# Graph attention on one core: where layer 3's row and head 0's factors are spread, and the order around them

### Which function is being tuned?

```python
def gat_layer(x, mask, W, a_src, a_dst, bias, concat):   # layer 1: 4 heads of 128, layer 2: 1 head of 256
    xl = (x @ W).reshape(B, N, H, F)
    asrc = einsum('bnhf,hf->bnh', xl, a_src)
    adst = einsum('bnhf,hf->bnh', xl, a_dst)
    e = leaky_relu(asrc[:, :, None, :] + adst[:, None, :, :], 0.2)
    e = where(mask[..., None], e, -1e9)
    out = einsum('bsdh,bshf->bdhf', softmax(e, axis=1), xl)
    return out + bias
...
h = maximum(_layernorm(x), 0)                  # x: 16 graphs x 512 nodes x 256
x = x + gat_layer2(elu(gat_layer1(h)))         # layers 1 and 2, mask = adj or the diagonal
h = maximum(_layernorm(x), 0)
Wh = h @ W; e = leaky(s_i[:, :, None] + s_j[:, None, :])   # layer 3, mask = adj
return x + leaky(einsum('bij,bjf->bif', softmax(where(adj > 0, e, -9e15), axis=1), Wh))
```

### Which lines change?

Layer 3's row (but in the last step) no longer comes from TensorE: SyncE stores the relative scores to DRAM, one element of 4 bytes at a time, ordered by node, loads the row broadcast into `row3`, and ScalarE writes the low branch, `row3` times the slope, into the PSUM bank. Head 0's factors take the way of the other heads from step 3 on. VectorE finds layer 1's peak before it makes layer 3's exponents, and TensorE turns that peak before layer 2's projection. Layer 2's projection copies, its peak and its scores come earlier in the lists of ScalarE and VectorE, and the weights of head 0 come later, after layer 3's. The exponentials of heads 1 and 2 come earlier on ScalarE. Left out of the diff below are declarations and two renamed buffers.

```diff
@@ -120,19 +120,24 @@
 SUMS = Ring(sums_order)
 WHOLE = Ring(uses(("hn1", KC), ("elu0", 1), ("hn2", KC), ("elu1", 1), ("elu2", 1), ("elu3", 1)))
-FROM_DRAM = (1, 2, 3)
+FROM_DRAM_SINCE = (3, 1, 0, 0)
 def by_act(s, name):
-    return name in [f"q1_{h}" for h in FROM_DRAM if h > 1 or s.t > 0]
+    if name == "row3":
+        return not s.last
+    return name in [f"q1_{h}" for h in range(HEADS) if s.t >= FROM_DRAM_SINCE[h]]
 def rows_order(s):
     if s.t == 0:
         return uses(("peak1", 1), ("q1_0", 1), ("q1_1", 1), ("q1_2", 1), ("q1_3", 1))(s)
-    return uses(("peak3", 1), ("row3", 1), ("peak1", 1), ("q1_0", 1), ("peak2", 1), ("q2", 1),
+    if s.t < FROM_DRAM_SINCE[0]:
+        return uses(("peak3", 1), ("peak1", 1), ("q1_0", 1), ("row3", 1), ("peak2", 1), ("q2", 1),
+                    ("q1_1", 1), ("q1_2", 1), ("q1_3", 1))(s)
+    return uses(("peak3", 1), ("peak1", 1), ("row3", 1), ("peak2", 1), ("q1_0", 1), ("q2", 1),
                 ("q1_1", 1), ("q1_2", 1), ("q1_3", 1))(s)
@@ -223,9 +229,10 @@
         h2T = [sb(f"h2T_{i}", [P, HEADS, NODES], F32R) for i in range(2)]
         whole = [sb(f"whole{i}", [P, NODES]) for i in range(2)]
         rz2 = sb("rz2", [P, NC])
-        low_row = sb("low_row", [P, NODES])
-        reach_row = sb("reach_row", [P, len(FROM_DRAM), NODES])
-        reach_dram = nc.dram_tensor("reach_dram", (len(FROM_DRAM), P, NC), F32).ap()
+        row3 = sb("row3", [P, NODES])
+        reach_row = sb("reach_row", [P, HEADS, NODES])
+        reach_dram = nc.dram_tensor("reach_dram", (HEADS, P, NC), F32).ap()
+        rel3_dram = nc.dram_tensor("rel3_dram", (NC, P), F32).ap()
         low_col = sb("low_col", [P, NC])
         z3 = sb("z3", [P, NC])
         rz3 = sb("rz3", [P, NC])
@@ -345,19 +362,27 @@
                 if s.front and s.after:
                     sp.wait_ge(mask_made, s.front.n + 1)
                     sp.dma_start(adj_in[:], adj_v[s.after.n]).then_inc(adj_loaded, 16)
+                if s.tail and not s.last:
+                    n = s.tail.n
+                    sp.wait_ge(reach_made[2], n + 1)
+                    sp.wait_ge(row3_landed, n * 16)
+                    sp.dma_start(rel3_dram.rearrange("c p -> p c"), sc3.rel[:, :, 0], allow_slow_non_contiguous=True).then_inc(rel3_stored, 16)
+                    sp.wait_ge(rel3_stored, n * 16 + 16)
+                    sp.wait_ge(expo_made, n * NC)
+                    sp.wait_ge(rows_written, ROWS_ACT.before(s))
+                    sp.dma_start(row3[:], spread(rel3_dram.rearrange("(o c) p -> o (c p)", o=1))
+                                 ).then_inc(row3_landed, 16)
                 if s.front:
                     n = s.front.n
                     sp.wait_ge(reach_made[0], n + 1)
-                    for h in FROM_DRAM:
+                    for h in range(HEADS):
                         sp.wait_ge(row_landed[h], landings(s, h))
-                    sp.dma_start(reach_dram.rearrange("h p c -> p h c"), sc1.reach_by_head[:, FROM_DRAM[0]:, :]
-                                 ).then_inc(reach_stored, 16)
+                    sp.dma_start(reach_dram.rearrange("h p c -> p h c"), sc1.reach_by_head[:]).then_inc(reach_stored, 16)
                     sp.wait_ge(reach_stored, n * 16 + 16)
                     sp.wait_ge(rows_written, ROWS_ACT.before(s))
-                    for h in FROM_DRAM:
+                    for h in range(HEADS):
                         if by_act(s, f"q1_{h}"):
-                            i = h - FROM_DRAM[0]
-                            sp.dma_start(reach_row[:, i, :], spread(reach_dram[i:i + 1].rearrange("h p c -> h (p c)"))
+                            sp.dma_start(reach_row[:, h, :], spread(reach_dram[h:h + 1].rearrange("h p c -> h (p c)"))
                                          ).then_inc(row_landed[h], 16)
                 if s.late:
                     sp.wait_ge(out_made, s.late.n * 2 + 2)
@@ -559,9 +584,19 @@
                 use, k = ROWS.use(s, f"q1_{h}")
                 act.wait_ge(rows_free, use - 1)
                 act.wait_ge(row_landed[h], landings(s, h) + 16)
-                nc.scalar.activation(rows_b[k][:].rearrange("p (c n) -> p c n", c=NC),
-                                     reach_row[:, h - FROM_DRAM[0], :].rearrange("p (n c) -> p c n", c=NC),
-                                     ACT.Exp, scale=-FALL).then_inc(rows_written, 1)
+                nc.scalar.activation(by_chunk(rows_b[k][:]), by_node(reach_row[:, h, :]), ACT.Exp, scale=-FALL
+                                     ).then_inc(rows_written, 1)
+
+            def low_row(s):
+
+                use, k = ROWS.use(s, "row3")
+                if s.last:
+                    act.wait_ge(rows_full, ROWS_PE.use(s, "row3")[0] + 1)
+                    nc.scalar.activation(row3[:], rows_b[k][:], ACT.Copy, scale=SLOPE).then_inc(low_row_made, 1)
+                else:
+                    act.wait_ge(rows_free, use - 1)
+                    act.wait_ge(row3_landed, s.tail.n * 16 + 16)
+                    nc.scalar.activation(rows_b[k][:], row3[:], ACT.Copy, scale=SLOPE).then_inc(rows_written, 1)
             def proj1(s, c):
                 for g in range(2):
@@ -597,36 +632,35 @@
                     from_proj(s, "proj1", 1, xl1[:, 0, GROUP1[1]])
                     proj1(s, 1)
                     proj1(s, 2)
+                if s.front:
+                    proj1(s, 3)
+                if s.t == 0:
+                    normalise(s.after, 0, norm1, x_in[s.after.slot], range(NC // 2, NC))
+                if s.front:
+                    score_exps(s.front, 0, sc1, y1[:, :, :, HEAD_DIM])
+                if s.back:
+                    from_proj(s, "proj2", 0, xl2[:, 0, :])
                 if s.tail:
-                    use, b = ROWS.use(s, "row3")
-                    act.wait_ge(rows_full, ROWS_PE.use(s, "row3")[0] + 1)
-                    nc.scalar.activation(low_row[:], rows_b[b][:], ACT.Copy, scale=SLOPE).then_inc(low_row_made, 1)
-                if s.front:
-                    proj1(s, 3)
+                    low_row(s)
+                if s.back:
+                    from_proj(s, "proj2", 1, xl2[:, 1, :])
                 if s.tail and not s.last:
                     exps3(s, 0)
-                if s.t == 0:
-                    normalise(s.after, 0, norm1, x_in[s.after.slot], range(NC // 2, NC))
+                if s.back:
+                    from_proj(s, "proj2", 2, xl2[:, 2, :])
                 if s.tail and not s.last:
                     exps3(s, 1)
+                if s.back:
+                    from_proj(s, "proj2", 3, xl2[:, 3, :])
+                if s.tail and not s.last:
                     exps3(s, 2)
-                if s.back:
-                    from_proj(s, "proj2", 0, xl2[:, 0, :])
-                if s.front:
-                    score_exps(s.front, 0, sc1, y1[:, :, :, HEAD_DIM])
-                if s.tail and not s.last:
                     exps3(s, 3)
-                if s.back:
-                    from_proj(s, "proj2", 1, xl2[:, 1, :])
-                if s.back:
-                    from_proj(s, "proj2", 2, xl2[:, 2, :])
-                if s.back:
-                    from_proj(s, "proj2", 3, xl2[:, 3, :])
+                if s.front and by_act(s, "q1_0"):
+                    spread_exp(s, 0)
                 if s.t == 0:
                     take_w2_w3()
                     round_w2_w3()
-                if s.front:
-
+                if s.t == 0:
                     mask_turned(s, 0)
                     mask_turned(s, 1)
                 if s.last:
@@ -644,6 +678,8 @@
                 if s.late:
                     leaky_out(s.late, 0)
                 if s.front and s.back:
+                    mask_turned(s, 0)
+                    mask_turned(s, 1)
                     spread_exp(s, 1)
                 if s.late and s.t != BATCHES:
                     leaky_out(s.late, 1)
@@ -674,6 +710,7 @@
                 if s.front:
                     turned_whole(s, "elu0", 0, ACT.Identity, minus_one[:])
                 if s.front and s.back:
+                    elu_exp(1, SUMS.use(s, "head1", 1)[0])
                     normalise(s.back, 1, norm2, xb[s.back.third], range(NC // 2))
                 if s.back:
                     normalise(s.back, 1, norm2, xb[s.back.third], range(NC // 2, NC))
@@ -681,7 +718,8 @@
                     leaky_out(s.tail, 0)
                 if s.front:
                     turned_hi(s, "elu0", 0, h2T, 0)
-                    elu_exp(1, SUMS.use(s, "head1", 1)[0])
+                    if not s.back:
+                        elu_exp(1, SUMS.use(s, "head1", 1)[0])
                 if s.back:
                     for k in range(KC):
                         if s.t == BATCHES:
@@ -689,8 +727,11 @@
                         else:
                             turned_whole(s, "hn2", k, ACT.Relu, 0.0)
                             turned_hi(s, "hn2", k, norm2.T, k)
-                if s.front:
-                    elu_exp(2, SUMS.use(s, "head2", 1)[0])
```

(105 more changed lines are left out.)

### Where does the old version spend its time?

One profiled execution on the slowest core, in us unless ns is written; L12 is line 12 of the kernel. 1 busy time (PEld: TensorE's weight loads), 2 busy tenths in 40 slices (PEclk: granted clock), 3 DMA queues, 4 the chain that ended last, 5 costly groups with the idle time before them and its releaser, 6 DMA issues.

```text
span 856.3 us, 16845 instructions
## 1 busy us (share of the span) xinstructions
PE 828.3 (97%) x6171; PEld 782.6 (91%) x6171; DVE 663.9 (78%) x1769; ACT 560.0 (65%) x1213; POOL 354.7 (41%) x373
## 2 busy tenths in 40 slices
PE   8988979999999999999999999999999999999997
PEld 8887979999999999999999999999999999999986
DVE  5747788887878888787887878778787887878754
ACT  3635757668675766866576676657667666765733
POOL 1622533434444443444344354434435443443420
PEclk8998989999999999999999999999999999999999
DMA  6211120221311112120212212021121202001001
GB/s 228 50 50 62 51 62 2 60 77 51 87 27 62 50 63 74 51 87 20 69 50 56 81 51 86 8 83 50 51 87 50 78 15 83 25 2 62 1 26 50
DMA packets 40001, 48.77 MB, mean 57 GB/s; under 512 B 8032, under 2 KB 25328, under 8 KB 39920
## 3 DMA queue, kind: packets, MB, share of 16 engines
q1 hardware_dynamic: 39920, 47.69, 17.9%
HBM read 39.20 MB, written 8.49 MB: 56 GB/s over the span
## 4 chain that ended last, share of the span: by engine, by line
PE 69%; ACT 12%; DVE 8%; POOL 7%; issue 3%; DMA 0%; DVEq 0%; ACTq 0%
PE proj L1163 26%; PE sums L1197 22%; PE sums L1236 12%; POOL hT L415 4%; ACT hn L515 3%; ACT whole L485 3%; ACT hT L491 3%; PE rows L1180 3%; DVE elu L891 2%; ACT elu L521 2%; POOL rstd L396 2%; PE turn L1214 2%; PE turn L1285 1%; PE rows L1172 1%; PE turn L1149 1%
## 5 line engine op out<-in xcount | busy, mean ns | idle before, releaser
L867 DVE SCALAR_TENSOR_TENSOR prob<-rows,r,mask 128x512 f32<-128x512 f32 x320 | 223.8, 742 | 46.5 <-PE rows L1180 46.5
L1197 PE MATMUL sums<-y,prob 128*128 128x129 f32 x2048 | 249.3, 279 | 1.6 <-issue 1.1
L1197 PEld LDWEIGHTS sums<-y,prob 128*128 128x128 f32 x2048 | 241.5, 195 | 4.3 <-issue 1.8
L1163 PE MATMUL proj<-w,hT 128*128 128x264 f32 (+2 forms) x1152 | 158.8, 294 | 0.6 <-DVE w L739 0.6
L1163 PEld LDWEIGHTS proj<-w,hT 128*128 128x128 f32 x1152 | 147.8, 194 | 2.5 <-issue 0.6
L476 ACT COPY xl<-proj 128x258 f32<-128x258 f32 (+2 forms) x256 | 94.5, 374 | 77.1 <-PE proj L1163 74.0
L415 POOL TENSOR_TENSOR hT<-whole,hT 128x512 fp32r<-128x512 f32 x60 | 75.3, 1278 | 138.0 <-ACT hT L491 138.0
L415 POOL TENSOR_TENSOR h2T<-whole,h2T 128x512 fp32r<-128x512 f32 x64 | 82.2, 1284 | 109.2 <-ACT h2T L491 109.2
L1197 PE MATMUL sums<-xl,prob 128*128 128x257 f32 x512 | 113.8, 379 | 0.0
L1236 PE MATMUL sums<-xl,prob 128*128 128x256 f32 x480 | 110.4, 378 | 0.0
L1197 PEld LDWEIGHTS sums<-xl,prob 128*128 128x128 f32 x512 | 95.7, 190 | 13.5 <-DVE prob L867 0.2
(11 more groups left out here) (109 smaller groups left out, 1071.5 us busy)
## 6 DMA issues: line engine op xcount, KB each, us to landing
adj_in<-in_adj SPq DMA_DIRECT2D x16, 1024.0 KB, 5.2
reach_row<-reach_dram SPq DMA_DIRECT2D x47, 256.0 KB, 3.6
x_in<-in_x SPq DMA_DIRECT2D x16, 512.0 KB, 3.7
out_x<-o SPq DMA_DIRECT2D x15, 512.0 KB, 3.0
prob<-in_L_gnn_W SPq DMA_DIRECT2D x1, 512.0 KB, 4.8
xl<-in_L_gnn_W SPq DMA_DIRECT2D x1, 512.0 KB, 7.3
out_x<-prob SPq DMA_DIRECT2D x2, 256.0 KB, 2.2
xl<-in_L_gnn_W SPq DMA_DIRECT2D x1, 256.0 KB, 7.5
```

The costliest lines, as they stand in the source:

```text
L867: nc.vector.scalar_tensor_tensor(out=into[:, c, :], in0=rows_b[k][:], scalar=sc.r[:, c, i:i + 1], in1=mask[b.slot][:, c, :], op0=ALU.max, ...
L1163: last = nc.tensor.matmul(proj_b[b][:, 0:n], parts[a][:, k, c * P:(c + 1) * P], w[v][k], start=(k == 0 and a == 0 and v == 0), stop=(k == ...
L1197: last = nc.tensor.matmul(sums_b[k][:, j * n:(j + 1) * n], weight[:, c, d * P:(d + 1) * P], y(c), start=(c == 0), stop=(c == NC - 1))
```

### How long did it take before?

| what | value |
|---|---|
| median of three runs | 854.7 us |
| the profiled execution's own time | 858.05 us |
| its span in the trace | 856.3 us |
| TensorE busy (matmuls), share of the span | 828.3 us, 97% |
| VectorE / ScalarE / GpSimd busy | 663.9 / 560.0 / 354.7 us |
| mean granted TensorE clock | 0.984 |
| store of the heads' reach to DRAM, issue to landing, median | 2.5 us |
| load of one row of 256 KB, issue to landing, median | 3.6 us |
| load of a graph's adjacency, 1024 KB, issue to landing, median | 5.2 us |

### What happened to the run time?

Change in run time: +11.7%.

The changed kernel takes 955.0 us (median of four runs, 952.33 to 957.47) against 854.7 us (four runs, 853.7 to 857.32): the ratio is 1.1165, 95% interval 1.1132 to 1.1199. It is 100 us slower. The profiled execution took 952.33 us, with a span of 950.5 us and a mean granted clock of 0.943.

The account below looks back on a forecast made before the run. The prediction took TensorE to bound the kernel: 854.7 less 12.3 us for spreads and 3 for an earlier elu, plus 3 for VectorE's late drain, gave 842.4 us; it predicted 843 us, between 837 and 852.

Parts of the forecast that it names:

- the latency of layer 3's row: Layer 3's row through DRAM: scores ready about 408.5 us, row there near 414.3 us, just ahead of ScalarE's need.
- the 4-byte store may take longer: Store of layer 3's row to DRAM: a possible delay beyond the heads' 2.1 us from store to loads, given no size.
- slower case: Late row holds ScalarE's projection copies, late drain holds the sums: 1.3 us in each of 14 steps, 857.5 us; slower 0.10.
- 28 spreads: TensorE loses four transposes a spread, layer 3's row in 15 steps and head 0's in 13: 0.44 us each, 12.3 us.
- an earlier elu: At the step's end, earlier exponentials of heads 1 and 2 cut TensorE's 0.21 us wait: about 3 us over 15 steps.
- VectorE's late drain: Head 0's sums drained later under VectorE's new order, freeing banks late for layer 2's sums: 0.2 us a step, 3 us.

### Why was the prediction wrong?

The forecast was 843 us, 837 to 852; the time is 955.0 us. The main cause of the outcome is the store of layer 3's row to DRAM, whose 512 single 4-byte elements, sent from 128 partitions, lie side by side there. It takes 8.2 us (median of 15 steps, 8.0 to 10.7). With the same store in 16-byte runs and nothing else changed the kernel took 834.4 us; with the 4-byte elements kept and set 64 bytes apart, and the load reading another tensor, it took 835.4 us in one run. Both leave the row's values out of place, so they show what the time hangs on and are no finished kernels.

- **The step that failed** is the latency of layer 3's row. The forecast took the store for 2.1 us, from the heads' store of the kernel before, added 3.6 us for the load, and had the row there about 5.8 us after the scores, "just ahead of ScalarE's need". It took 13.0 us: 8.2 for the store and 4.8 for the load. The heads' store writes 16-byte runs, so its row in the profile was no measure for single elements side by side. With layer 3's store writing 512 runs of 16 bytes the store took 2.8 us and the load 3.2 us, 6.0 together, and the kernel 835.0 us (one run): at nearly the latency that was forecast the row is in time. The forecast named the risk ("the 4-byte store may take longer") and gave it no time.
- **How it reaches the end.** The forecast's slower case had the late row hold ScalarE's projection copies, which is what happened, but priced it at 1.3 us a step (and 857.5 us in all, where its 18 us lost and 15 gained give 857.7). In the step from 431.41 to 487.47 us, 56.06 us long, the chain has 5.66 us of idle TensorE, then 12 matmuls in 2.95 instead of 1.45 us and 8 in 1.96 instead of 1.73 us, part of them at a granted clock of 0.50. That is 5.66 + 1.50 + 0.23 = 7.39 us, and the kernel with the fast store (16-byte runs) has steps of 48.67 us: 48.67 + 7.39 = 56.06. The next step loses 5.51 us idle and 2.8 us after it. Over 15 rows the spans of these two kernels differ by 950.5 - 833.0 = 117.5 us, 7.8 us a row. TensorE's busy time grew by 840.2 - 808.1 = 32.1 us of that, for the same matmuls at a mean granted clock of 0.943 against 0.992, and its idle time by the other 85.4 us.
- **The order of ScalarE was not the fault.** With the slow store kept and ScalarE's low branch (the row times the slope) made after all four projection copies the kernel took 958.7 us (one run): TensorE then waited 6.0 us in a step for layer 2's peak, which VectorE takes behind layer 3's exponents.
- **The gain that was forecast is real, and was set too low.** The forecast had 28 spreads, 12.3 us, and 3 us from an earlier elu. With the row back on TensorE and all else as changed the kernel took 838.9 us; with the store in 16-byte runs 834.4 us against 856.3 us, 21.9 us instead of 12.3 net. The steps of the kernel before take 50.1 us (the one from 401.23 to 451.55 us took 50.32), those of the kernel with the fast store 48.7 us. Two spreads are 0.88 us of these 1.4, and the next point takes 0.26 us back, so about 0.8 us a step came from elsewhere. Most of it is probably two stops of the weight loads that the kernel before had in each step and the kernel with the fast store has not, 0.25 to 0.34 us and 0.40 us:

```profile
418.16 1.50 PEld L1163 LDWEIGHTS proj<-w,h2T 128*128 128x128 f32 x12 [0.34 <-ACT xl L476]
...
451.55 0.42 PEld L1214 LDWEIGHTS turn<-ident,elu 128*128 128x128 f32 x4 [0.40 <-DVE elu L891]
```

  The forecast saw only the second, and as 0.21 us of matmul idle.
- **VectorE's late drain** of head 0's sums, put at 0.2 us a step and 3 us in all, came about as it was forecast. The 64 matmuls of head 0's and layer 2's sums took 10.52 us on the chain of the kernel before and 10.78 us with the store in 16-byte runs, in each of 13 steps, and the weight loads between them waited for VectorE there. The first line below is the kernel before, the second the kernel with 16-byte runs, the third that kernel's waits (total us, times, longest us):

```profile
427.34 10.52 PE sums L1197 x64
...
413.71 10.78 PE sums L1253 x64
...
PEld sums L1253 <- DVE z L926: 3.3, 14, 1.0
```

The Trainium skill, "DMA: Bandwidth & Descriptors", in its section "Specifications", has transfers under 512 B done by read-modify-write, and in its section "Rules for kernel authors" a strided last dimension lowered to one descriptor for each element, to be rearranged into a contiguous one. The packets agree with the second: the kernel with 16-byte runs has 48,242 and the changed kernel 54,002, which is 5,760 = 15 x 384 more, the difference between 512 and 128 a store. With the first the runs agree in part only: 512 elements of 4 bytes took 1.8 us when set apart and 8.2 us side by side, so a small write is not slow by itself, but only close beside others. That the writes read, change and write back a shared stretch of DRAM and wait for each other would explain it, but no run here shows the mechanism or how long that stretch is; only a spacing of 64 bytes was tried.

### What carries over to other kernels?

Price a small store by a store of the same pattern, not of the same byte count: look at the run that it writes and at what else is written next to it, and where columns of many partitions must become a row, let each partition write its run in one piece, or set the elements apart. Here the first then needs the values brought back to node order behind the load, the second a load of elements set apart; no run tried either. When a DMA round trip is put under an engine that runs in program order, ask which engine stands behind the landing and what it holds up next: here one late row stopped ScalarE, VectorE and TensorE, and moving the wait in ScalarE's list only let it reach TensorE by way of VectorE (958.7 us). In a kernel that keeps TensorE at 97%, a few us of idle time in each step are paid again in part by the clock after it.

### What did the runs show of the hardware?

- The same 512 elements of 4 bytes went to DRAM in 8.2 us side by side and in 1.8 us at a spacing of 64 bytes. With 256 runs of 8 bytes side by side a store took 3.0 us (median), and with runs of 16 bytes 2.8 us for 512 of them and 1.4 us for 128.
- In the two steps read closely TensorE's granted clock was 1.00 while the matmuls ran and fell to 0.50 (1.2 GHz) before an idle time of 5.66 and 5.51 us was over; it stayed there for about 3 us and about 5 us of the work behind it. In all 15 steps, after 5.4 to 7.7 us without a matmul, the first 12 matmuls took 2.95 us; at full clock 12 such matmuls take 1.45 us on the chain.
- A load of 256 KB that took 3.6 us (median) for the heads took 4.8 us for layer 3's row in the changed kernel, where the heads' store was issued 0.5 us behind it; that store (8 KB) took 5.4 us, against 2.6 us with the row made by TensorE. With the 16-byte store ahead, where the heads' store follows 4 us later, they took 3.9 and 2.7 us. What shares the time between them wasn't tried.
